# Quantised feed-forward of a two-layer transformer: layer norm's moments moved, scales of x and hid merged, order of work rewritten

## Chip, cores, metric

One NeuronCore of one Trainium2 chip. The metric is the device time of one execution in microseconds. Engines are called PE (TensorE), DVE (VectorE), ACT (ScalarE), POOL (GpSimd) and SP (SyncE, which issues DMAs).

## What is computed

Two layers over 8192 tokens (128 sequences of 64) of 128 numbers. Each layer adds cross attention and a feed-forward to x. Layer 0's feed-forward is a mixture of 64 experts; layer 1's is a dense one whose inputs and weights are rounded to the FP4 grid in blocks of 16. Cut to what matters here:

```
x = x + tanh(g_xattn[0]) * attention0(layernorm(x), ctx, mask)
x = x + tanh(g_ffn[0])   * experts(layernorm(x))
x = x + tanh(g_xattn[1]) * attention1(layernorm(x), ctx)
x = x + tanh(g_ffn[1])   * ffn(layernorm(x))

layernorm(x) = (x - mean) / sqrt(var + 1e-5)
ffn(x)       = fp4(silu(fp4(x) @ fp4(w_gate).T) * (fp4(x) @ fp4(w_up).T)) @ fp4(w_down).T
fp4(x)       : per block of 16, scale = max(max|x| / 6, 1e-12);
               x / scale rounded to 0, .5, 1, 1.5, 2, 3, 4, 6 (with sign), times scale
```

## The kernel before

x stays in SBUF as x_all: 128 partitions x 64 tiles (T) x 128 numbers, a tile being 128 tokens. The kernel runs phases one after the other: setup, attention of layer 0, tables and experts, attention of layer 1 (attention_phase(..., 1), with the gather of the experts' rows in it), and at last ffn_phase. Every phase is a software pipeline: each engine runs body(s) for steps s = 0 to LAST (run_steps; the middle steps in a loop unrolled by four), and lag(s, l) says that a piece of work of item s - l belongs to step s. Within a step the order of the lines in body is the order of the engine's queue. Engines wait on semaphores by count; an Event holds the count that a step and a number within the step stand for. Instructions of one engine that depend on each other wait on semaphores as well.

**Attention of layer 1** (step = one tile). POOL's body1 (line 372) issues six indirect gathers per tile (line 380) and, every second step, a power for two tiles (power, line 346, written L351). DVE's body (line 827) norms the tile (norm_first), waits for the gathered rows and adds them six times (add_up, L659), and between those adds takes the row maxima of the scores (L853), builds k_sb (L868) and finishes attention for an older tile (L884, L898, L909, L915). L915 writes the finished tile into x_all, lag z + 3 = 7.

**ffn_phase** (line 1580; step = two tiles, NP = 32 pairs). Before, layer norm was in it: DVE's bn_stats (L1781), bn_aggr (L1790), f_var (L1798), POOL's power (L1683), DVE's shift (L1771), ACT's normalisation into f_xn (L1740). x is then quantised (256 numbers per partition, 16 blocks), transposed (L1721), copied by ACT (L1750), multiplied with gate and up weights (L1715). ACT makes silu (L1746), DVE the product f_hid (L1777), which is quantised too (704 numbers, 44 blocks), transposed (L1728), copied (L1755, L1758), multiplied with w_down (L1706), and DVE adds the result to x_all (L1806). SP stores it.

Quantising is: largest absolute value of a block (largest, L1484), scale (L1497), reciprocal (L1500), t = x * inv (L1503), the exponent's bits of t as c (L1507), c = max(c, 1) * 1.5 * 2^22 (L1510), then t + c, minus c, times scale. Adding and subtracting c is the rounding. For x these last three run on POOL (round_off, L1516, L1518, L1520). For f_hid the addition is DVE's (L1802), the other two POOL's (L1692, L1694). In a step DVE takes h and x alternately in each of these passes (quantise); h has lag 4, x lag 1, the final add lag 6.

```
t + c  : c = 1.5 * 2^22 * max(2^e, 1), with 2^e the power of two below |t|
```

## Time and profile before

| | |
|---|---|
| median of 3 runs | 1821.45 us (1817.0 to 1822.61) |
| profiled execution, its own time | 1819.3 us |
| its span | 1817.6 us |
| PE busy | 1394.5 us (77%) |
| DVE busy | 1401.2 us (77%) |
| POOL busy | 1148.1 us (63%) |
| ACT busy | 750.1 us (41%) |
| DVE's tenths in the last 6 of 40 slices (from 1545 us) | 9 9 9 9 9 7 |

The profile lists instructions with start and duration in microseconds. In groups by form the columns are line, engine, operation, output<-input with shapes (partitions x numbers), count | busy us, mean ns of one | idle us before them and what ended it. In brackets of a timeline stands how long the engine was idle before the instruction and what released it. A duration of a DVE or POOL instruction includes time in which the instruction was issued and could not go on, so busy is not the same as working. Names of tiles are those of the program with the layer's or buffer's number left out; f_ tiles belong to ffn_phase.

### The profile page before, as it was taken

The page shows a single profiled execution, that of the slowest core. Times are in us where ns is not written, and L with a number is a line of the kernel's source. Part 1 is how long each engine was busy: PE and PEld are TensorE (multiplying, and loading weights), DVE is VectorE, ACT ScalarE, POOL GpSimd, SP SyncE. Part 2 cuts the span into 40 slices and gives each one's busy share as a digit, 9 for nine tenths or more (in the row PEclk, how much of TensorE's full clock was granted, in tenths as well). Part 3 has the DMA queues.
Part 4 walks back from the last instruction along what each step waited for, and adds up shares of the span by engine and source line. Part 5 has one row for each costly group of instructions (what it writes and reads, how often), then busy time and mean ns, then how long its engine had stood idle before and what let it go on. Part 6 is the DMA issues. An engine that isn't in the chain of part 4 may idle for free. (4 is left out here: it accounts for less than half of the span.)

```text
span 1817.6 us, 45911 instructions
## 1 busy us (share of the span) xinstructions
PE 1394.5 (77%) x11754; PEld 974.5 (54%) x11755; DVE 1401.2 (77%) x4640; ACT 750.1 (41%) x1835; POOL 1148.1 (63%) x1257
## 2 busy tenths in 40 slices
PE   3988888888883918999992578888877786677666
PEld 1655555555552517888881345555544454455445
DVE  5687877877876518888885677787777776999997
ACT  1555455455451204555551244433444344333332
POOL 2017777777776763444445777777777761788885
PEclk9999899899895859999996687777888778888998
DMA  5412222222211945777772222222222220000000
GB/s 175 114 25 66 64 60 64 61 59 65 64 54 41 277 123 158 214 217 218 217 209 78 64 67 65 65 62 65 64 65 64 63 56 7 9 15 17 14 17 21
DMA packets 218821, 155.53 MB, mean 86 GB/s; under 512 B 93955, under 2 KB 201861, under 8 KB 217861
## 3 DMA queue, kind: packets, MB, share of 16 engines
q0 software_dynamic: 31744, 65.08, 12.2%
q1 hardware_dynamic: 116724, 46.18, 9.4%
q10 hardware_dynamic: 70288, 43.52, 8.2%
q8 instruction: 28, 0.46, 0.1%
q14 instruction: 37, 0.30, 0.1%
HBM read 87.55 MB, written 67.11 MB: 85 GB/s over the span
## 5 line engine op out<-in xcount | busy, mean ns | idle before, releaser
L380 POOL DMA_INDIRECT rows<-rows_out,slot x384 | 370.1, 964 | 131.1 <-issue 106.3
L368 POOL DMA_INDIRECT rows_in<-to_send,slot x324 | 315.6, 974 | 105.7 <-issue 104.8
L449 PEld LDWEIGHTS pt_ps<-const_sb,probs 128*128 128x128 f32 x1024 | 118.1, 151 | 229.3 <-issue 223.0
L449 PE MATMUL pt_ps<-const_sb,probs 128*128 128x128 f32 x1024 | 179.6, 302 | 66.2 <-ACT probs_t L582 65.3
L659 DVE SCALAR_TENSOR_TENSOR x_all<-rows,weights,x_all 128x128 f32 (+1 forms) x384 | 133.4, 347 | 121.3 <-DMA rows<-rows_out,slot 118.6
L1252 POOL DMA_DIRECT2D xin<-rows_in x224 | 120.8, 539 | 164.0 <-issue 152.0
L853 DVE TENSOR_REDUCE neg_max<-score_ps 128x8 bf16<-128x512 f32 x256 | 169.5, 685 | 34.0 <-PE score_ps L416 33.0
L612 ACT ACTIVATE probs<-score_ps 128x512 f32<-128x512 f32 x256 | 142.8, 595 | 113.5 <-PE score_ps L426 110.3
L416 PE MATMUL score_ps<-k_sb,q_sb 64*64 64x512 f32 x1024 | 179.0, 778 | 0.0
L490 PE MATMUL b_ps<-v_sb,probs_t 128*64 128x18 f32 x4096 | 171.3, 218 | 6.3 <-ACT probs_t L602 0.2
L490 PEld LDWEIGHTS b_ps<-v_sb,probs_t 128*64 128x64 f32 x4096 | 146.5, 143 | 39.6 <-issue 22.7
L582 ACT ACTIVATE probs_t<-pt_ps 128x512 f32<-128x512 f32 x128 | 76.4, 597 | 175.3 <-PE pt_ps L449 175.2
L1265 PE MATMUL gu_ps<-wgu_sb,xt_sb 128*128 x896 | 131.9, 291 | 3.4 <-ACT xt_sb L1306 1.9
L1355 DVE COPY wd_now<-wd_sb 64x128 f32 x448 | 106.5, 238 | 30.6 <-issue 24.9
L351 POOL TENSOR_TENSOR rstd<-var_eps,minus_half 128x2 f32<-128x2 f32 x64 | 46.7, 730 | 125.4 <-DVE var_eps L641 125.0
L1265 PEld LDWEIGHTS gu_ps<-wgu_sb,xt_sb 128*128 128x128 f32 x896 | 110.6, 194 | 21.2 <-issue 14.9
L426 PE MATMUL score_ps<-neg_max,ident_b 128*128 128x512 bf16 x256 | 92.2, 416 | 34.0 <-DVE neg_max L853 33.8
L1706 PE MATMUL f_y_ps<-w_dn,f_hqt 128*128 128x128 f32 (+1 forms) x384 | 62.4, 323 | 69.2 <-DVE x_all L1806 65.3
L602 ACT ACTIVATE probs_t<-pt_ps 128x512 f32<-128x512 f32 x128 | 76.4, 597 | 50.3 <-PE pt_ps L449 47.2
L1706 PEld LDWEIGHTS f_y_ps<-w_dn,f_hqt 128*128 128x128 f32 (+1 forms) x384 | 55.7, 228 | 76.8 <-issue 41.3
L1273 PE MATMUL xt_ps<-const_sb,xin 128*128 128x128 f32 x448 | 68.6, 277 | 35.2 <-DMA xin<-rows_in 35.2
L868 DVE SCALAR_TENSOR_TENSOR k_sb<-proj_ps,bk_sb,const_sb 128x512 f32<-128x512 f32 x128 | 95.3, 747 | 0.0
(237 smaller groups left out, 3294.4 us busy)
## 6 DMA issues: line engine op xcount, KB each, us to landing
...
cx<-in_ctx SPq DMA_DIRECT2D x256, 64.0 KB
...
```

Of the source, the lines that this page charges most:

```text
L368: pool.indirect_dma_start(M["rows_in"][:, :], bass.IndirectOffsetOnAxis(ap=slot[:, s.k % 4, j:j + 1], axis=0), to_send[:, s.k % 4, :], Non ...
L380: pool.indirect_dma_start(rows[:, s.k % 2, j, :], None, M["rows_out"][:, :], bass.IndirectOffsetOnAxis(ap=slot4[:, s.k % 4, j:j + 1], axis ...
L416: mm = pe.matmul(score_ps[64 * c:64 * c + 64, b, r, :], q_sb[half, b ^ 1, 64 * c:64 * c + 64], k_sb[half, b ^ 1, c, :, :], start=(layer == ...
L449: mm = pe.transpose(pt_ps[:, c, :], probs[:, (s.k - 1) % 2, (4 * r + c) * P:(4 * r + c + 1) * P], ident)
L490: mm = pe.matmul(PV[64 * c:64 * c + 64, 18 * g:18 * g + 18], probs_t[:, (s.k) % 2, g, 64 * c:64 * c + 64], v_sb[:, (s.k - 2) % 4, c, g, :, ...
L612: nc.scalar.activation(probs[:, b, 512 * r:512 * r + 512], score_ps[:, b, r, :], ACT.Exp)\
L659: v.scalar_tensor_tensor(out=xt, in0=rows[:, b, n - 1, :], scalar=at_tile(M["weights"], t)[:, n - 1:n], in1=xt, op0=ALU.mult, op1=ALU.add) ...
L853: v.tensor_reduce(neg_max[:, b, HH * r:HH * r + HH], score_ps[:, b, r, :].rearrange("p (h k) -> p h k", k=S), AX_X, ALU.max, negate=True). ...
L1252: pool.dma_start(xin[:, s.k % 4, u, :], M["rows_in"][bass.ds(r, P), :])\
L1265: mm = pe.matmul(gu_ps[:, b, u, :], xt_sb[:, b ^ 1, u, :], wgu[:, bass.ds(e, 1), :].rearrange("p a d -> p (a d)"), start=True, stop=True)
L1355: ins = v.tensor_copy(wd_sb[rows, b, u // 2, :], wd[rows, bass.ds(e, 1), :].rearrange("p a d -> p (a d)"))
L1706: mm = pe.matmul(y_ps[:, P * u:P * u + P], hqt[0:f1 - f0, b ^ 1, u, j, :], w_dn[0:f1 - f0, j, :], start=(j == 0), stop=(j == 2))
```

## The change

Moments. DVE takes mean and variance of a finished tile in attention of layer 1 (moments_out, one step after the tile's L915, ahead of the wait for gathered rows) and copies them to mv1. The power 1/sqrt(var + eps) of the first 48 tiles is one POOL instruction in step T of that phase, that of the last 16 one at the start of ffn_phase; the shifts likewise on DVE, ACT's first normalisation needing only the first 48. Layer 1's attention gets one more step.

Rounding constant. The mask keeps only two bits of t's exponent (0x40800000), and c is then made by one ACT pass, c * 1.25 * 2^22 + 1.25 * 2^22, in place of DVE's maximum and product.

Merging. Scale, reciprocal, mask and ACT's pass are taken over h and x of a step in one instruction each (60 blocks, 960 numbers). Largest value and t stay separate. The buffers amax, scale, inv, t, c and q hold both, h first.

Orders and lags. x is now lag 0, its transpose 1, gate and up 2, f_hid 3, the addition t + c of h (h_sum, DVE) and POOL's two h passes 4, h's transpose 5, down 6, the final add 7, the store 8. On POOL h goes ahead of x in a step, on DVE the order is f_hid, h_sum, final add, largest h, largest x, scale, reciprocal, t of h, t of x, mask. PE's order is h's transposes, gate and up, x's transposes, down (before: down, gate and up, x's transposes, h's). ACT's is normalisation, h's copies, silu, x's copy, the constant (before: normalisation, silu, x's copy, h's copies). The buffers that hold moments in ffn_phase are gone.

```diff
+REST = 3 * T // 4
+def first_moments(v, M, lo, hi):
+    return v.tensor_scalar(M["var0"][:, lo:hi, :], M["mv1"][:, lo:hi, 1:2], EPS, None, ALU.add)
+def first_shifts(v, M, lo, hi):
+    return v.scalar_tensor_tensor(out=M["mean0"][:, lo:hi, :], in0=M["mv1"][:, lo:hi, 0:1], scalar=-1.0,
+                                  in1=M["rstd0"][:, lo:hi, :], op0=ALU.mult, op1=ALU.mult)
...
-    tail = PLACE + 2 - (4 - 1) if layer == 0 else z + 3
+    tail = PLACE + 2 - (4 - 1) if layer == 0 else z + 4
...
+            moments = ev("moments", z + 4, per=3)
...
             def body1(s):
+                if s.const and s.s == T:
+                    pool.wait_ge(M["var_done"], 1)
+                    nc.gpsimd.tensor_tensor(M["rstd0"][:, 0:REST, :], M["var0"][:, 0:REST, :],
+                                            M["minus_half"][:, 0:1].unsqueeze(1).to_broadcast([P, REST, 1]),
+                                            ALU.pow).then_inc(M["rstd_done"], 1)
                 if lag(s, ln_lag + 1) and (s.k - ln_lag) % 2 == 0:
...
+            def moments_out(s):
+                b = s.k % 2
+                if lag(s, z + 4):
+                    t = s.back(z + 4)
+                    dve.wait_ge(added.sem, added.count(s.back(1), 2))
+                    apart()
+                    v.bn_stats(stats_out[:, b, :], at_tile(x_all, t)).then_inc(moments.sem, 1)
+                    dve.wait_ge(moments.sem, moments.count(s, 1))
+                    apart()
+                    v.bn_aggr(mv_out[:, b, :], stats_out[:, b, :]).then_inc(moments.sem, 1)
+                    dve.wait_ge(moments.sem, moments.count(s, 2))
+                    v.tensor_copy(at_tile(M["mv1"], t), mv_out[:, b, :]).then_inc(moments.sem, 1)
+                if s.const and s.s == T:
+                    dve.wait_ge(moments.sem, moments.count(s.back(1)))
+                    first_moments(v, M, 0, REST).then_inc(M["var_done"], 1)
+                if s.const and s.s == LAST:
+                    dve.wait_ge(M["rstd_done"], 1)
+                    first_shifts(v, M, 0, REST).then_inc(M["shift_done"], 1)
+                    dve.wait_ge(moments.sem, moments.count(s))
...
                 routing(s, 2)
+                if layer == 1:
+                    moments_out(s)
                 add_up(s, 1)
...
+TOP_BITS = 0x40800000
+STEP_ONE = 1.25 * 2.0 ** 22
...
+    LAST = NP - 1 + 8
...
+        xn_c = ev("f_xn_c", 0)
+        x_q, h_q = ev("f_x_q", 0, 2), ev("f_h_q", 3, 2)
+        both_q, magic = ev("f_both_q", 0, 3, 3), ev("f_magic", 0, 1, 3)
+        x_end, h_sum, h_end = ev("f_x_end", 0, 3), ev("f_h_sum", 4), ev("f_h_end", 4, 2)
+        xt, xt_c = ev("f_xt", 1), ev("f_xt_c", 1)
+        gu, silu = ev("f_gu", 2, 2), ev("f_silu", 2)
+        hid_c = ev("f_hid_c", 3)
+        ht, ht_c = ev("f_ht", 5), ev("f_ht_c", 5)
+        down, x_done = ev("f_down", 6), ev("f_x_done", 7)
+        stored = Slots([sem(f"f_st{j}") for j in range(2)], 8, NP - 1 + 8)
...
+        def both(s):
+            return (0 if lag(s, 3) else HB), (HB + XB if lag(s, 0) else HB)
...
         @block.gpsimd
         def _(pool):
             def body(s):
                 b = s.k % 2
+                if lag(s, 4):
+                    pool.wait_ge(h_sum.sem, h_sum.count(s))
+                    nc.gpsimd.tensor_tensor(h_blocks(q, b ^ 1), h_blocks(q, b ^ 1), h_blocks(c, b ^ 1), ALU.subtract)\
+                        .then_inc(h_end.sem, 1)
+                    pool.wait_ge(h_end.sem, h_end.count(s, 1))
+                    pool.wait_ge(ht.sem, ht.count(s.back(1)))
+                    nc.gpsimd.tensor_tensor(in_blocks(hq[:, b, :, :]), h_blocks(q, b ^ 1), each(scale, b ^ 1, 0, HB),
+                                            ALU.mult).then_inc(h_end.sem, 1)
                 if lag(s, 0):
-                    pool.wait_ge(ln.sem, ln.count(s))
-                    nc.gpsimd.tensor_tensor(rstd[:, b, :, :], var_eps[:, b, :, :],
-                                            M["minus_half"][:, 0:1].unsqueeze(1).to_broadcast([P, 2, 1]),
-                                            ALU.pow).then_inc(rs.sem, 1)
-                for a in x_arrays(s):
+                    pool.wait_ge(magic.sem, magic.count(s))
+                    nc.gpsimd.tensor_tensor(x_blocks(q, b), x_blocks(t, b), x_blocks(c, b), ALU.add)\
+                        .then_inc(x_end.sem, 1)
+                    pool.wait_ge(x_end.sem, x_end.count(s, 1))
+                    nc.gpsimd.tensor_tensor(x_blocks(q, b), x_blocks(q, b), x_blocks(c, b), ALU.subtract)\
+                        .then_inc(x_end.sem, 1)
+                    pool.wait_ge(x_end.sem, x_end.count(s, 2))
                     pool.wait_ge(xt.sem, xt.count(s.back(1)))
-                    round_off(nc.gpsimd, pool, a)
-                for a in h_arrays(s):
-                    pool.wait_ge(ht.sem, ht.count(s.back(1)))
-                    pool.wait_ge(a.sem, a.count(7))
-                    nc.gpsimd.tensor_tensor(a.r, a.r, a.c, ALU.subtract).then_inc(a.end.sem, 1)
-                    pool.wait_ge(a.end.sem, a.end.count(s, 1))
-                    nc.gpsimd.tensor_tensor(a.out, a.r, a.each_scale, ALU.mult).then_inc(a.end.sem, 1)
+                    nc.gpsimd.tensor_tensor(in_blocks(xq[:, b, :, :]), x_blocks(q, b), each(scale, b, HB, HB + XB),
+                                            ALU.mult).then_inc(x_end.sem, 1)
+            pool.wait_ge(M["var_done"], 2)
+            nc.gpsimd.tensor_tensor(rstd[:, REST:T, :], M["var0"][:, REST:T, :],
+                                    M["minus_half"][:, 0:1].unsqueeze(1).to_broadcast([P, T - REST, 1]),
+                                    ALU.pow).then_inc(M["rstd_done"], 1)
             run_steps(pool, (8, NP), LAST, body)
...
+                if s.within(magic.first, magic.last):
+                    lo, hi = both(s)
+                    act.wait_ge(both_q.sem, both_q.count(s))
+                    nc.scalar.activation(c[:, b, lo:hi, :], c[:, b, lo:hi, :], ACT.Identity, bias=step_one[:, 0:1],
+                                         scale=STEP_ONE).then_inc(magic.sem, 1)
...
-                h, x = h_arrays(s), x_arrays(s)
-                if lag(s, 1):
-                    dve.wait_ge(rs.sem, rs.count(s.back(1)))
-                    dve.wait_ge(xn_c.sem, xn_c.count(s.back(2)))
-                    v.scalar_tensor_tensor(out=shift[:, b ^ 1, :, :], in0=mv[:, b ^ 1, :, 0:1], scalar=-1.0,
-                                           in1=rstd[:, b ^ 1, :, :], op0=ALU.mult, op1=ALU.mult).then_inc(shift_c.sem, 1)
-                if lag(s, 4):
+                if lag(s, 3):
                     dve.wait_ge(silu.sem, silu.count(s.back(1)))
                     dve.wait_ge(gu.sem, gu.count(s.back(1)))
-                    dve.wait_ge(hq_c.sem, hq_c.count(s.back(1), 4))
+                    dve.wait_ge(h_q.sem, h_q.count(s.back(1)))
                     v.tensor_tensor(hid[:, :, :], sg[:, b ^ 1, :, :], u_ps[:, :, 0:F], ALU.mult).then_inc(hid_c.sem, 1)
-                if lag(s, 0):
-                    own_wait(dve, idle)
-                    for u in range(2):
-                        ins = v.bn_stats(stats[:, u, :], one(s, u))
-                    ins.then_inc(ln.sem, 1)
-                for a in h:
-                    dve.wait_ge(hq_end.sem, hq_end.count(s.back(2)))
-                    largest(v, dve, a)
-                if lag(s, 0):
-                    dve.wait_ge(ln.sem, ln.count(s, 1))
-                    own_wait(dve, idle)
-                    for u in range(2):
-                        ins = v.bn_aggr(mv[:, b, u, :], stats[:, u, :])
-                    ins.then_inc(ln.sem, 1)
-                for a in x:
-                    dve.wait_ge(xq_end.sem, xq_end.count(s.back(2)))
-                    largest(v, dve, a)
-                if lag(s, 0):
-                    dve.wait_ge(ln.sem, ln.count(s, 2))
-                    dve.wait_ge(rs.sem, rs.count(s.back(2)))
-                    v.tensor_scalar(var_eps[:, b, :, :], mv[:, b, :, 1:2], EPS, None, ALU.add).then_inc(ln.sem, 1)
-                quantise(v, dve, h + x)
-                for a in h:
-                    dve.wait_ge(a.sem, a.count(6))
-                    v.tensor_tensor(a.r, a.t, a.c, ALU.add).then_inc(a.sem, 1)
-                if lag(s, 6):
-                    dve.wait_ge(down.sem, down.count(s))
-                    x2 = two(s.back(6))
+                if lag(s, 4):
+                    dve.wait_ge(magic.sem, magic.count(s.back(1)))
+                    dve.wait_ge(h_end.sem, h_end.count(s.back(1)))
+                    v.tensor_tensor(h_blocks(q, b ^ 1), h_blocks(t, b ^ 1), h_blocks(c, b ^ 1), ALU.add)\
+                        .then_inc(h_sum.sem, 1)
+                if lag(s, 7):
+                    dve.wait_ge(down.sem, down.count(s.back(1)))
+                    x2 = two(s.back(7))
                     v.scalar_tensor_tensor(out=x2, in0=y_ps[:, 0:2 * P].rearrange("p (u d) -> p u d", d=D),
                                            scalar=M["tanh_g"][:, 3:4], in1=x2, op0=ALU.mult, op1=ALU.add)\
                         .then_inc(x_done.sem, 1)
+                if s.within(both_q.first, both_q.last):
+                    lo, hi = both(s)
+                    if lag(s, 3):
+                        dve.wait_ge(hid_c.sem, hid_c.count(s))
+                        dve.wait_ge(both_q.sem, both_q.count(s.back(2)))
+                        v.tensor_reduce(amax[:, b, 0:HB], in_blocks(hid[:, :, :]), AX_X, ALU.max,
+                                        apply_absolute_value=True).then_inc(h_q.sem, 1)
+                    if lag(s, 0):
+                        dve.wait_ge(xn_c.sem, xn_c.count(s))
+                        dve.wait_ge(both_q.sem, both_q.count(s.back(2)))
+                        v.tensor_reduce(amax[:, b, HB:hi], in_blocks(xn[:, :, :]), AX_X, ALU.max,
+                                        apply_absolute_value=True).then_inc(x_q.sem, 1)
+                    dve.wait_ge(h_q.sem, h_q.count(s, 1))
+                    dve.wait_ge(x_q.sem, x_q.count(s, 1))
+                    dve.wait_ge(h_end.sem, h_end.count(s.back(1)))
+                    dve.wait_ge(x_end.sem, x_end.count(s.back(2)))
+                    v.tensor_scalar(scale[:, b, lo:hi], amax[:, b, lo:hi], 1.0 / 6.0, 1e-12, ALU.mult, ALU.max)\
+                        .then_inc(both_q.sem, 1)
+                    dve.wait_ge(both_q.sem, both_q.count(s, 1))
+                    v.reciprocal(inv[:, b, lo:hi], scale[:, b, lo:hi]).then_inc(both_q.sem, 1)
+                    dve.wait_ge(both_q.sem, both_q.count(s, 2))
+                    if lag(s, 3):
+                        v.scalar_tensor_tensor(out=h_blocks(t, b), in0=in_blocks(hid[:, :, :]), scalar=BELOW,
+                                               in1=each(inv, b, 0, HB), op0=ALU.mult, op1=ALU.mult).then_inc(h_q.sem, 1)
+                    if lag(s, 0):
+                        v.scalar_tensor_tensor(out=x_blocks(t, b), in0=in_blocks(xn[:, :, :]), scalar=BELOW,
+                                               in1=each(inv, b, HB, hi), op0=ALU.mult, op1=ALU.mult).then_inc(x_q.sem, 1)
+                    dve.wait_ge(h_q.sem, h_q.count(s))
+                    dve.wait_ge(x_q.sem, x_q.count(s))
+                    v.tensor_scalar(c[:, b, lo:hi, :].bitcast(I32), t[:, b, lo:hi, :].bitcast(I32), TOP_BITS, None,
+                                    ALU.bitwise_and).then_inc(both_q.sem, 1)
+            first_moments(v, M, REST, T).then_inc(M["var_done"], 1)
+            v.memset(step_one[:, :], STEP_ONE).then_inc(M["shift_done"], 1)
+            dve.wait_ge(M["rstd_done"], 2)
+            first_shifts(v, M, REST, T).then_inc(M["shift_done"], 1)
...
```

## Rows read from the trace of the kernel before

**Rows 1.** Windows by stage: the last phase's steady part.
```profile
core 0: us, PE busy (x) PEld busy (x) DVE busy (x) ACT busy (x) POOL busy (x), PEclk, DMA share, GB/s
1563.00:1779.00 216.00, 149.73 (x718) 110.90 (x719) 216.00 (x545) 74.09 (x155) 186.91 (x156) 0.89 0.05 15
```

**Rows 2.** The instruction group that writes f_hid.
```profile
engine op xcount: duration ns min/median/max, first and last start us, forms
L1777 DVE TENSOR_TENSOR f_hid<-f_sg,f_u_ps x32: 872/874/889, 1546.5 to 1801.7; 128x704 f32<-128x704 f32 x32
```

**Rows 3.** Timeline of one steady step, DVE and POOL.
```profile
1660.74 1.30 POOL L1516 TENSOR_TENSOR f_xt<-f_xt 128x256 f32<-128x256 f32 x1 [0.88 <-DVE f_xt L1510]
...
1661.38 0.47 DVE L1806 SCALAR_TENSOR_TENSOR x_all<-f_y_ps,tanh_g,x_all 128x256 f32 x1
...
1661.99 0.87 DVE L1777 TENSOR_TENSOR f_hid<-f_sg,f_u_ps 128x704 f32<-128x704 f32 x1
...
1662.12 0.73 POOL L1518 TENSOR_TENSOR f_xt<-f_xt 128x256 f32<-128x256 f32 x1
...
1662.93 0.62 POOL L1520 TENSOR_TENSOR f_xq<-f_xt,f_xk 128x256 f32<-128x256 f32 x1
1663.18 0.86 DVE L1484 TENSOR_REDUCE f_hk<-f_hid 128x44 f32<-128x704 f32 x1
...
1663.51 1.67 POOL L1692 TENSOR_TENSOR f_ht<-f_ht 128x704 f32<-128x704 f32 x1
...
1664.12 0.38 DVE L1484 TENSOR_REDUCE f_xk<-f_xn 128x16 f32<-128x256 f32 x1
...
1664.42 0.78 DVE L1798 TENSOR_SCALAR f_var<-f_mv 128x2 f32<-128x2 f32 x1
...
1665.26 1.39 POOL L1694 TENSOR_TENSOR f_hq<-f_ht,f_hk 128x704 f32<-128x704 f32 x1
...
1665.79 1.60 DVE L1503 SCALAR_TENSOR_TENSOR f_ht<-f_hid,f_hk 128x704 f32<-128x704 f32 x1
...
1667.31 0.41 DVE L1503 SCALAR_TENSOR_TENSOR f_xt<-f_xn,f_xk 128x256 f32<-128x256 f32 x1
...
1669.72 0.47 DVE L1806 SCALAR_TENSOR_TENSOR x_all<-f_y_ps,tanh_g,x_all 128x256 f32 x1
```

**Rows 4.** Timeline of the ramp, around POOL's first wait.
```profile
1552.10 0.89 DVE L1802 TENSOR_TENSOR f_ht<-f_ht 128x704 f32<-128x704 f32 x1
1552.33 1.26 POOL L1516 TENSOR_TENSOR f_xt<-f_xt 128x256 f32<-128x256 f32 x1 [2.45 <-DVE f_xt L1510]
1552.90 0.71 DVE L1771 SCALAR_TENSOR_TENSOR f_shift<-f_mv,f_rstd 128x2 f32<-128x2 f32 x1
```

**Rows 5.** Groups by form, 1595 to 1761 us.
```profile
L1755 ACT ACTIVATE f_hqt<-f_h_ps 128x512 f32<-128x512 f32 x21 | 12.5, 597 | 14.0 <-PE f_h_ps L1728 14.0
...
L1507 DVE TENSOR_SCALAR f_ht<-f_ht 128x704 int32<-128x704 int32 x20 | 10.3, 514 | 0.0
...
L1500 DVE RECIPROCAL f_hk<-f_hk 128x44 f32<-128x44 f32 x20 | 8.6, 428 | 0.0
...
L1507 DVE TENSOR_SCALAR f_xt<-f_xt 128x256 int32<-128x256 int32 x20 | 5.6, 281 | 0.0
...
L1497 DVE TENSOR_SCALAR f_hk<-f_hk 128x44 f32<-128x44 f32 x20 | 3.5, 173 | 0.0
```

**Rows 6.** Timeline: ScalarE's first pass of the last phase.
```profile
1535.54 0.88 ACT L1740 ACTIVATE f_xn<-x_all,f_shift,f_rstd 128x128 f32<-128x128 f32 x2 [5.04 <-DVE f_shift L1771]
```

**Rows 7.** Groups of POOL: the power in bulk of layer 0.
```profile
L387 POOL TENSOR_TENSOR rstd<-var,minus_half 128x56 f32<-128x56 f32 x1 | 9.3, 9267 | 0.7 <-POOLq L943 0.7
```

**Rows 8.** Timeline of POOL, the drain of layer 1.
```profile
1498.10 0.74 POOL L351 TENSOR_TENSOR rstd<-var_eps,minus_half 128x2 f32<-128x2 f32 x1 [7.52 <-DVE var_eps L641]
```

**Rows 9.** Groups of DVE, 1100 to 1490 us of layer 1.
```profile
L659 DVE SCALAR_TENSOR_TENSOR x_all<-rows,weights,x_all 128x128 f32 x286 | 99.2, 347 | 77.3 <-DMA rows<-rows_out,slot 75.4
...
L633 DVE BATCH_NORM_STATS2 stats<-x_all 128x6 f32 x48 | 14.0, 291 | 0.0
...
L637 DVE BATCH_NORM_AGGREGATE mean_var<-stats 128x2 f32<-128x6 f32 x48 | 8.7, 182 | 0.0
```

**Rows 10.** Timeline of DVE: the shortest wait for gathered rows that I found.
```profile
1466.65 0.38 DVE L659 SCALAR_TENSOR_TENSOR x_all<-rows,weights,x_all 128x128 f32 x1 [0.71 <-DMA rows<-rows_out,slot]
```

124 lines of the change are left out of this document (54 added, 70 removed).

## Prediction

> **What bounds the kernel now.** I read the windows by stage first. In the last phase (1563 to 1779 us) VectorE (DVE) is busy 216.00 of 216.00 us and GpSimd (POOL) 186.91 [rows 1]. The product f_hid appears once per pair of tiles, 32 times from 1546.5 to 1801.7 [rows 2]; that is 31 intervals of 8.23 us on average. One steady step runs from the residual add at 1661.38 to the next at 1669.72, 8.34 us [rows 3].
>
> A busy share of 100% does not say that DVE works all that time, so next I read the durations inside that step. The TENSOR_SCALAR of f_var writes two numbers and takes 0.78 us; it ends at 1665.20, just after POOL's L1692 (1663.51 + 1.67 = 1665.18). The h product L1503 takes 1.60 us, where 0.89 would be in keeping with the other passes over 704 elements; POOL's L1694 ends at 1666.65, and L1503 ends 0.74 later [rows 3]. It holds in the other direction too: POOL's L1516 takes 1.30 us, though the same number of elements takes 0.73 in L1518 [rows 3]. In rows 4 its cause is seen: DVE's two-input add L1802 runs to 1552.99, L1516 has been waiting since 1552.33 and ends at 1553.59, and the tiny DVE instruction issued at 1552.90, behind L1802, takes 0.71 us and ends at 1553.61. So GpSimd's passes exclude DVE's instructions with two SBUF inputs and its TENSOR_SCALARs; one waits till the other is done. And **an instruction of POOL that waits goes ahead of the next one of DVE**, even where DVE's follows without a gap. Reductions, and DVE instructions that read PSUM, run beside POOL (f_hk's reduction at 1663.18 and f_hid at 1661.99 overlap POOL's passes at normal length) [rows 3]. Hence the step is a chain through one shared resource: POOL's five passes from 1661.44 (0.60 before L1516's end) to 1666.65, 5.2 us, then DVE's excluding passes, 3.1 us; together 8.3.
>
> **The last phase, part by part.** Removed from each step: two bn_stats, two bn_aggr, f_var (0.78, nearly all of it waiting), shift, POOL's power of two elements, the h and x passes with max and multiply (L1510), and the separate scales, reciprocals and masks of x. DVE's own work falls by more than 2 us, but POOL's five large passes stay: 0.73 + 0.73 + 0.62 + 1.67 + 1.39 = 5.14 us [rows 3]. What is left of DVE that excludes them is h_sum, scale, two products and the mask.
>
> Prices of the merged forms over 60 blocks (960 elements): the mask costs 514 ns for 704 elements and 281 for 256 [rows 5], so 0.65 for 960. The reciprocal has 428 ns for 44 [rows 5], at most 0.58 for 60; I take 0.56. The scale has 173 ns for 44 [rows 5], 0.18 for 60. The ScalarE pass has no row: 597 ns for 512 elements [rows 5] gives 1.12 in proportion, and not under 0.9 with a fixed part taken off; with a bias I take 1.07. Each dependent instruction starts about 0.03 after the end before it, 0.11 later than an independent one, which starts some 0.08 before that end. Four links are now single that were interleaved between h and x, so merging costs about as much as it saves. The Trainium skill ("Perfetto Trace Analysis", section Optimizing Scalar/DVE Operations) says that grouping into larger operations helps a saturated engine, at about 60 ns of access overhead each; by that the three merges would give 0.18 us a step, by the rows about nothing. No term below uses it.
>
> Now the steady step by hand, with 0 where the mask of the last step ends. ScalarE's pass ends at 1.11. f_hid (to 0.80) hides most of it. h_sum waits for it, with about 0.1 for the handover: 1.22 to 2.11. POOL's x add is released by the same pass and ends behind h_sum at 2.69 (0.58 behind DVE's end, as in [rows 3, 4]), its subtraction runs 2.77 to 3.50. DVE meanwhile does the residual add (to 2.50), the h reduction (to 3.28) and the x reduction (to 3.58), all beside POOL. The scale takes 3.61 to 3.79, POOL's x product ends at 4.29, the reciprocal at 4.38. The h product takes 4.41 to 5.30. POOL's h subtraction, waiting since 4.37, then goes ahead: 6.83. The x product gets in between: 7.12. POOL's h product has been waiting: 8.37. Only then the mask: **8.90**. Then POOL has nothing to do until the ScalarE pass is over again, because its h work is gone and its x work waits for that pass. That is the mechanism I expect: 5.1 us of POOL, of which DVE's non-excluding work covers little beyond x, and 1.7 us in which POOL idles. If POOL wins the first near tie (x add ahead of h_sum), the same list gives 8.95; if it wins the second (x product ahead of scale) 8.8 to 8.9. So the period is 8.8 to 9.0, against 8.34.
>
> The number of intervals stays 31 (f_hid lags 3 steps now, 4 before). The first, from a step without h_sum, is about 5.5. The following 28 carry x and h: 28 x 8.90 = 249.2, less 0.6 since the first three have no residual add. The last two, with h alone (h subtraction beside reduction, one wait of 0.6 at the scale, one of 0.8 at the product), take about 6.45 each. Together 267.0, against 1801.7 - 1546.5 = 255.2 [rows 2]: **+11.8**.
>
> **Ramp and tail.** At the start the first xn no longer has to wait for the moments; before, it came at 1535.54 [rows 6], now perhaps 1534.7. But DVE waits for POOL's power over 16 tiles before its first step. POOL took 9.27 us for 56 elements [rows 7] and 0.74 for 2 [rows 8]: in proportion 2.9 for 16, and I take 3.5, since a first element may cost more. So DVE starts on x at about 1538.5, 2 us later than before. Steps 1 and 2 have the ScalarE pass queued behind the copy of xq's transpose, so it waits for POOL and PE; the lag shorter by one pays for that. I put the first f_hid at 1548.7: **+2.2**, between 0 and +4. At the tail, the last f_hid is followed by one more ScalarE pass (0.82) with its handovers and by two waits for POOL, the h sum coming in the step after: **+2.3**, between 0 and +4.
>
> **Layer 1.** It gains one bn_stats (291 ns), one bn_aggr (182) [rows 9] and a copy of two numbers (taken like the small scale of [rows 5], 0.17) per tile, about 0.7 us with the waits on each other. They stand before the wait for the gathered rows. Behind that wait are queued the row adds, both row maxima (TensorE's shift waits for them) and k_sb. In that wait DVE idles 75.4 us over 47 tiles, 1.6 on average [rows 9], down to 0.71 [rows 10]. So I cost them at nothing; with that cover gone they would cost 64 x 0.7 = 45. Some tiles exceed it by a tenth: bound 0 to +4, taken +0.5 together with the last tile's moments. The power over 48 tiles costs about 8 us by [rows 7, 8] and begins near 1490.5 on POOL, which idled for 7.52 us before its last power at 1498.10 [rows 8]; it may push that by 0.7, and the xn that uses it is normalised only in the next step. Nothing.
>
> The sum: 11.8 + 2.2 + 2.3 + 0.5 = +16.8. The profiled span of 1817.6 becomes 1834.4, its own time of 1819.3 becomes 1836. The median of 1821.45 lies 2.15 above the profiled execution; it becomes **1838**. A measurement here can tell about 0.3%, 5.5 us.
>
> **Rivals.** (a) *DVE keeps the port over its products and mask.* Then x's product follows h's at once (5.63), POOL's h subtraction ends at 7.16, the mask at 7.69, and POOL's h product runs under the ScalarE pass until 8.94, so that h_sum comes at 1.28: period 7.75. 28 x 1.15 = 32 us less than above: 1806, faster. For it: every passage is a matter of 0.03 to 0.08 us, and the shared resource would be in use almost throughout. Against it: 0.71 us of the instruction in [rows 4]. It decides from there: every step in which POOL's h product comes before the mask loses 1.15 us. Chance 0.20. (b) *A mixture*, some handovers per step or some steps going one way, period 8.1 to 8.5, 1816 to 1827: 0.16. (c) *DVE's own work is the bound.* Without waits its list is 6.3 us a step; 28 x 2.6 = 73 less than the forecast, 1765. Against it are all waits in [rows 3]. The same section of the Trainium skill says that offloading to ScalarE may make sense where DVE is saturated, which is this outcome; it warns of GpSimd sharing in the next sentence. Chance 0.03. (d) *Layer 1 pays*: the added work is partly behind the landed rows, +10 on top of the forecast, 1848: 0.05. Forecast as worked out, 1830 to 1846: 0.56.
>
> **Chances.** Slower by over 0.3%: the forecast, (d) and a small part of (b), 0.62. Within: 0.10. Faster: (a), (c) and the rest of (b), 0.28. The range 1804 to 1846 takes in (a), (b) and the forecast with the bounds of ramp, tail and layer 1. The forecast's own is 1830 to 1846.
>
> **What would show it.** In the after-profile: f_hid every 8.9 us; the x product at about 1.8 to 1.9 us instead of 0.41 and the mask at about 1.8 instead of 0.65, as they wait for POOL; POOL with an idle of 1 to 2 us before its x add, released by ScalarE; h_sum released by ScalarE. A mask of 0.65 us with f_hid every 7.8 would show (a). Layer 1's gathers should keep their spacing, and DVE's idle before the gathered rows should fall by 0.7. The forecast is wrong if the first handover rule does not hold between large passes, or if the ScalarE pass is much shorter than 0.9.

## The result

The changed kernel takes 1835.86 us (median of 5 runs, 1832.06 to 1840.28) against 1821.45 of before (5 runs too, with the range given above); the ratio is 1.0087, 95% interval 1.0065 to 1.0109. It is slower by 14.4 us by the medians and 15.8 by the ratio, where +16.8 was forecast. A ratio here is an estimate of its own and not the quotient of the two medians, so the two can differ by about a tenth of a per cent. Its profiled execution took 1838.5 us, span 1836.9; that is 19.3 more than the profiled span of before. Where those 19.3 lie is read from the starts of the same instructions in both traces:

| stretch | before | after | difference | forecast |
|---|---|---|---|---|
| up to layer 1's first row add | 979.04 | 980.85 | +1.8 | 0 |
| from there to its last residual add | 553.64 | 554.19 | +0.55 | +0.5 |
| to the first f_hid | 13.81 | 16.20 | +2.4 | +2.2 |
| 31 intervals of f_hid | 255.16 | 265.02 | +9.9 | +11.8 |
| last f_hid to the end of the span | 15.95 | 20.64 | +4.7 | +2.3 |

The first row is not the change's: nothing ahead of layer 1 differs in the program, and in the profiles of the experiments that point lies anywhere from 976.5 to 982.7. The other four rows add up to 17.5.

The window of the last phase in the profile after, to be set beside [rows 1]:

```profile
core 0: us, PE busy (x) PEld busy (x) DVE busy (x) ACT busy (x) POOL busy (x), PEclk, DMA share, GB/s
1563.00:1779.00 216.00, 151.39 (x669) 104.29 (x670) 202.99 (x244) 91.32 (x173) 150.92 (x123) 0.85 0.04 14
```

DVE is still busy 203 of 216 us though it has far less to do (244 instructions instead of 545). POOL, whose five large passes are the same, fell from 186.91 to 150.92, above all because the power of two elements is gone, which was counted busy for 1.6 us in every step before:

```profile
1666.60 1.60 POOL L1683 TENSOR_TENSOR f_rstd<-f_var,minus_half 128x2 f32<-128x2 f32 x1
```

It waits there for DVE's h product, which ends at 1667.39 [rows 3], and ends 0.81 us after it. But DVE's x product, issued at 1667.31 while the power waits, takes its usual 0.41 us [rows 3]. So the prediction's rule that a waiting instruction of POOL goes ahead of DVE's next one is seen for POOL's large passes and not for this small one. The groups by form of the steady part (line, engine, operation, output<-input and shapes, count | busy us, mean ns | idle us before, releaser) show what the passes cost now:

```profile
L1859 DVE SCALAR_TENSOR_TENSOR f_t<-f_hid,f_inv 128x704 f32<-128x704 f32 x19 | 35.3, 1855 | 0.7
L1722 POOL TENSOR_TENSOR f_hq<-f_q,f_scale 128x704 f32<-128x704 f32 x19 | 33.8, 1780 | 2.2 <-POOL f_q L1718 1.4
...
L1862 DVE SCALAR_TENSOR_TENSOR f_t<-f_xn,f_inv 128x256 f32<-128x256 f32 x19 | 25.7, 1351 | 0.0
L1726 POOL TENSOR_TENSOR f_q<-f_t,f_c 128x256 f32<-128x256 f32 x20 | 25.1, 1258 | 47.7 <-ACT f_c L1811 47.7
...
L1811 ACT ACTIVATE f_c<-f_c,f_step_one 128x960 f32<-128x960 f32 x20 | 21.9, 1095 | 63.4 <-DVE f_c L1866 63.4
...
L1866 DVE TENSOR_SCALAR f_c<-f_t 128x960 int32<-128x960 int32 x19 | 12.5, 660 | 0.7
L1853 DVE TENSOR_SCALAR f_scale<-f_amax 128x60 f32<-128x60 f32 x19 | 12.5, 659 | 0.7
```

The h product takes 1855 ns and the x product 1351, where 890 and 420 are their lengths without a wait (seen in e4 below); POOL sits idle 47.7 us, 2.4 a step, until ScalarE's constant is there. And one step of the timeline, DVE and POOL with ScalarE's pass, as [rows 3] shows it for before:

```profile
1689.34 0.89 DVE L1829 TENSOR_TENSOR f_q<-f_t,f_c 128x704 f32<-128x704 f32 x1 [0.36 <-ACT f_c L1811]
1689.38 1.44 POOL L1726 TENSOR_TENSOR f_q<-f_t,f_c 128x256 f32<-128x256 f32 x1 [2.18 <-ACT f_c L1811]
...
1691.70 0.62 POOL L1733 TENSOR_TENSOR f_xq<-f_q,f_scale 128x256 f32<-128x256 f32 x1
1691.78 0.59 DVE L1853 TENSOR_SCALAR f_scale<-f_amax 128x60 f32<-128x60 f32 x1
...
1692.28 1.67 POOL L1718 TENSOR_TENSOR f_q<-f_q,f_c 128x704 f32<-128x704 f32 x1
...
1692.97 1.73 DVE L1859 SCALAR_TENSOR_TENSOR f_t<-f_hid,f_inv 128x704 f32<-128x704 f32 x1
...
1694.03 1.91 POOL L1722 TENSOR_TENSOR f_hq<-f_q,f_scale 128x704 f32<-128x704 f32 x1
...
1694.62 1.60 DVE L1862 SCALAR_TENSOR_TENSOR f_t<-f_xn,f_inv 128x256 f32<-128x256 f32 x1
...
1696.26 0.66 DVE L1866 TENSOR_SCALAR f_c<-f_t 128x960 int32<-128x960 int32 x1
1696.94 0.89 DVE L1825 TENSOR_TENSOR f_hid<-f_sg,f_u_ps 128x704 f32<-128x704 f32 x1
1696.95 1.09 ACT L1811 ACTIVATE f_c<-f_c,f_step_one 128x960 f32<-128x960 f32 x1 [2.00 <-DVE f_c L1866]
...
1698.12 0.72 POOL L1726 TENSOR_TENSOR f_q<-f_t,f_c 128x256 f32<-128x256 f32 x1 [2.18 <-ACT f_c L1811]
```

Read it as a chain. h_sum (1689.34) goes first, POOL's x addition behind it ends at 1690.82. POOL subtracts (1690.90 to 1691.63), and its x product (1691.70) starts 0.08 us before DVE's scale (1691.78), which waits for it. POOL's h subtraction comes next, DVE's h product waits until 1693.95 and ends at 1694.70. POOL's h product has been waiting since 1694.03 and goes ahead, so that the x product, issued at 1694.62, takes 1.60. The mask is free. Then ScalarE's pass (1.09 us), and POOL has nothing from 1695.94 to 1698.12. From f_hid's start at 1696.94 to that of the step before lie 8.8 us: the intervals settle at 8.74 to 8.88, mean of the 28 that carry x and h 8.79, against 8.34 before.

The step shown is of the commonest kind, 13 of the 28. The kinds differ by who wins a near tie, two instructions of DVE and POOL that are issued within about 0.1 us of each other. From the fourth step on the kinds repeat in a pattern of four steps. In one of four POOL's x addition is first (as the last line above shows, 1698.12); h_sum then takes 1.43 us, the scale 1.42 and the x product 0.41. In another one of four the scale is free (0.19) and the h product takes 2.27. The intervals hardly differ, so the means in the groups above are mixtures of three kinds. The first three full steps are of a fourth kind, in 8.53 to 8.56 us and still without a residual add; there the h product is free (0.89) and two instructions wait:

```profile
1561.53 1.89 DVE L1862 SCALAR_TENSOR_TENSOR f_t<-f_xn,f_inv 128x256 f32<-128x256 f32 x1
1563.53 1.65 DVE L1866 TENSOR_SCALAR f_c<-f_t 128x960 int32<-128x960 int32 x1
```

### The profile page after: what moved, and what is told of

It reads as the page before. It is cut to its first block and busy times, and to the rows that moved or that the text cites. A ratio compares the mean times of both kernels' runs of the same rounds, so it can differ in the third digit from the quotient of the medians.

```text
span 1836.9 us, 45770 instructions
## 1 busy us (share of the span) xinstructions
PE 1414.7 (77%) x11754; PEld 981.0 (53%) x11755; DVE 1433.2 (78%) x4494; ACT 777.7 (42%) x1870; POOL 1130.8 (62%) x1227
## 5 line engine op out<-in xcount | busy, mean ns | idle before, releaser
L623 ACT ACTIVATE probs_t<-pt_ps 128x512 f32<-128x512 f32 x128 | 76.4, 597 | 50.8 <-PE pt_ps L470 47.7
L644 DVE TENSOR_SCALAR xn<-x_all,mean_var,rstd 128x128 f32 (+1 forms) x128 | 44.9, 350 | 56.9 <-POOL rstd L367 49.3
L1758 PE MATMUL f_g_ps<-w_gu,f_xqt 128*128 128x352 f32 x128 | 65.8, 653 | 28.6 <-issue 23.2
```

## The experiments

The experiments ran on three chips, each beside runs of the kernel before on the same chip; the ratio is to those, and medians of different chips are not to be compared directly. The mean interval is that of f_hid over the 28 steps that carry h and x (last minus first start, less the first interval and the last two).

| kernel | median us | before on the same chip, us | ratio to before, 95% interval | f_hid every |
|---|---|---|---|---|
| before | 1821.45 | | 1 | 8.34 |
| after | 1835.86 | 1821.45 | 1.0087 (1.0065 to 1.0109) | 8.79 |
| e1_hold_product | 1826.99 | 1822.75 | 1.0010 (0.9993 to 1.0028) | 8.34 |
| e2_xn_psum | 1827.21 | 1822.75 | 1.0020 (1.0005 to 1.0035) | 8.36 |
| e3_moments_only | 1824.96 | 1822.75 | 1.0008 (0.9994 to 1.0021) | 8.36 |
| e4_pool_one_block | 1763.14 (one run) | 1823.94 | | 6.32 |
| e5_constant_on_dve | 1829.22 | 1822.75 | 1.0031 (1.0013 to 1.0048) | 8.50 |
| e6_both_psum | 1817.68 | 1823.94 | 0.9965 (0.9946 to 0.9984) | 8.09 |
| e7_amax_psum | 1798.04 | 1823.94 | 0.9868 (0.9848 to 0.9889) | 7.34 |
| e8_amax_psum_hold | 1792.61 | 1823.94 | 0.9821 (0.9793 to 0.9849) | 7.22 |
| e9_late_shifts | 1839.54 | 1826.54 | 1.0068 (1.0041 to 1.0095) | 8.79 |
| e10_all | 1791.07 | 1826.54 | 0.9804 (0.9782 to 0.9825) | 7.19 |

### Is it DVE's work or the exclusion? One part alone, and POOL's work taken away

e3: the kernel before, with only the moments moved. Its ffn_phase loses all of the following per step, and POOL's power of two elements with it, and takes rstd0 and mean0 as the change does:

```diff
-                if lag(s, 1):
-                    ...
-                    v.scalar_tensor_tensor(out=shift[:, b ^ 1, :, :], ...).then_inc(shift_c.sem, 1)
-                        ins = v.bn_stats(stats[:, u, :], one(s, u))
-                        ins = v.bn_aggr(mv[:, b, u, :], stats[:, u, :])
-                    v.tensor_scalar(var_eps[:, b, :, :], mv[:, b, :, 1:2], EPS, None, ALU.add).then_inc(ln.sem, 1)
```

> The kernel before with one part of the change alone: moments taken in layer 1, powers in bulk, shifts from there. It takes bn_stats, bn_aggr, f_var and shift from each step of the last phase, 1.4 us of DVE time by their starts in the trace. Handover theory: POOL's five passes (5.2 us) and DVE's excluding passes (3.1 us) are untouched, so f_hid stays at 8.3 us per step and the time within 0.3% of 1821 us, plus 0 to 2 for the start. Rival (DVE's busy time is its work and bounds the step): f_hid every 6.9 us, 1821 - 43 = 1778 us.

Measured: 1.0008, f_hid every 8.36. 1.4 us of DVE's time per step were taken away and nothing came of it; the rival had 6.9. The groups by form show where they went:

```profile
L1547 DVE SCALAR_TENSOR_TENSOR f_ht<-f_hid,f_hk 128x704 f32<-128x704 f32 x21 | 35.1, 1671 | 0.0
...
L1541 DVE TENSOR_SCALAR f_hk<-f_hk 128x44 f32<-128x44 f32 x20 | 26.8, 1338 | 0.0
```

The h product is as long as before (1.67 us, and 1.60 in [rows 3]), and the scale of h, 173 ns in [rows 5], now does the waiting that f_var did: DVE arrives earlier and waits longer for POOL. This settles that the gain that the first part of the change seems to offer was never on the path.

e4: after, POOL's passes on the first block only.

```diff
-                    nc.gpsimd.tensor_tensor(x_blocks(q, b), x_blocks(t, b), x_blocks(c, b), ALU.add)\
+                    nc.gpsimd.tensor_tensor(x_blocks(q, b)[:, 0:1, :], x_blocks(t, b)[:, 0:1, :], x_blocks(c, b)[:, 0:1, :], ALU.add)\
```

(and so the other four)

> The changed kernel with POOL's five passes of the last phase cut to the first block of 16 numbers each (the rounding of all other blocks is left out); all waits stay. It measures what DVE and ScalarE alone need per step. Handover theory: DVE's list without waiting for POOL, f_hid every 6.3 us, h product 0.89, x product 0.42, mask 0.66, scale 0.2; time about 1836 - 29 x 2.5 = 1763 us. Rival (DVE's passes are slow by themselves in their new forms, or the chain through ScalarE's pass is the bound): f_hid stays above 8 us.

Measured: 1763.14 us, f_hid every 6.32, and DVE's groups by form at the lengths they have by themselves:

```profile
L1859 DVE SCALAR_TENSOR_TENSOR f_t<-f_hid,f_inv 128x704 f32<-128x704 f32 x19 | 16.9, 892 | 0.7
...
L1862 DVE SCALAR_TENSOR_TENSOR f_t<-f_xn,f_inv 128x256 f32<-128x256 f32 x19 | 8.0, 419 | 0.0
...
L1853 DVE TENSOR_SCALAR f_scale<-f_amax 128x60 f32<-128x60 f32 x19 | 3.7, 193 | 0.7
```

So of the 8.79 us, 6.3 are DVE's list with ScalarE's pass, and 2.5 go with POOL's work. The durations account for them: h product, x product and scale are 0.96, 0.93 and 0.47 us shorter here, 2.4 together. So it is waits inside DVE's instructions, and not slow new forms of them. The 6.3 are also the period that rival (c) of the prediction had. This run shortens POOL's passes as well as what they exclude; that the wait comes of exclusion is shown by the next three.

### Who makes the wait: operands moved to PSUM

e2: ScalarE writes xn into PSUM, and the x transposes share the banks of the h transposes.

```diff
-        t_ps = ps("f_t_ps", [P, 512])
+        xn_ps = ps("f_xn_ps", [P, 512])
+        xn = xn_ps[:, 0:2 * P].rearrange("p (u d) -> p u d", d=D)
...
-                        mm = pe.transpose(t_ps[:, P * u:P * u + P], xq[:, b ^ 1, u, :], ident)
+                    pe.wait_ge(ht_c.sem, ht_c.count(s))
+                        mm = pe.transpose(h_ps[:, u, 3 * P:4 * P], xq[:, b ^ 1, u, :], ident)
```

> The changed kernel with ScalarE writing xn into a PSUM bank of its own (the x transposes move into the spare columns of the bank of the h transposes for it). DVE's x product then has one SBUF input. Handover theory: it no longer waits behind POOL's h subtraction, the mask is already waiting when that ends and goes before POOL's h product, which runs under ScalarE's pass: x product 0.45 us instead of 1.35, f_hid every 7.5 to 7.7 us, 1836 - 29 x 1.2 = 1801 us (1797 to 1806). Rival (the work of DVE bounds the step and waits are small): no change, 1836 us.

Measured: the x product takes 0.41 us as expected, but f_hid comes every 8.36, not 7.6, and the ratio is 1.0020. The expectation missed. The first line is the mask at the end of a step of the common kind (8.28 us, three of four), the others are the step after it, of the rarer kind (8.91 us, one of four):

```profile
1688.34 1.39 DVE L1869 TENSOR_SCALAR f_c<-f_t 128x960 int32<-128x960 int32 x1
...
1693.65 1.67 POOL L1719 TENSOR_TENSOR f_q<-f_q,f_c 128x704 f32<-128x704 f32 x1
...
1693.96 1.41 DVE L1856 TENSOR_SCALAR f_scale<-f_amax 128x60 f32<-128x60 f32 x1
...
1695.97 1.64 DVE L1862 SCALAR_TENSOR_TENSOR f_t<-f_hid,f_inv 128x704 f32<-128x704 f32 x1
...
1697.53 0.41 DVE L1865 SCALAR_TENSOR_TENSOR f_t<-f_xn_ps,f_inv 128x256 f32<-128x256 f32 x1
```

The expectation had the mask ahead of POOL's h product. In three of four steps POOL's h product, held up by DVE's h product, goes first, and the mask takes 1.39 us instead of 0.66. In the fourth the scale is issued 0.31 behind POOL's h subtraction (1693.96 against 1693.65) and waits 1.2 us, and the h product waits too. The exclusion held, the place of the wait did not: a step has several near ties, and which one is lost changes when another is moved.

e6 puts f_hid into PSUM as well, e7 the largest values too:

```diff
+        hid = u_ps[:, :, 0:F]
+        amax = u_ps[:, 0, F:F + 2 * (HB + XB)].rearrange("p (a n) -> p a n", a=2)
...
+                if lag(s, 2):
+                    pe.wait_ge(h_q.sem, h_q.count(s))
+                    pe.wait_ge(both_q.sem, both_q.count(s, 1))
+                    for u in range(2):
+                        mm = pe.matmul(u_ps[:, u, 0:F], xqt[:, b ^ 1, u, :], w_gu[:, F:2 * F], start=True, stop=True)
```

(e6 is without the second and the fifth line)

> As e2_xn_psum, and DVE writes f_hid over f_u_ps in PSUM too (TensorE makes u last in its step and waits for the h product for it). Now neither product has two SBUF inputs; h_sum, scale and mask still exclude POOL. With POOL's x addition first, as seen in e2, the scale still waits behind the h subtraction (1.4 us) and the mask behind or before the h product. Handover theory: h product about 0.95 to 1.0 us instead of 1.64, f_hid every 7.3 to 8.0 us, 1827 - 29 x 0.8 = 1804 us (1798 to 1813). Rival (the wait only moves to the next excluding pass in full): 8.4 us as in e2, 1827 us.

> As e6_both_psum, and the largest values are kept in spare columns of f_u_ps, so that the scale's TENSOR_SCALAR reads PSUM. If it is the form with both operands in SBUF that excludes POOL, the scale runs beside the h subtraction: 0.2 us instead of 1.4, f_hid every 7.0 to 7.8 us, 0 to 20 us faster than e6. If every TENSOR_SCALAR excludes POOL whatever it reads: scale stays at 1.4 us, time as e6.

Measured for e6: 0.9965, f_hid every 8.09 and 1818 us, outside the expected 7.3 to 8.0 and 1798 to 1813, between the expectation and its rival (8.4 us, 1827 us). DVE's groups by form in e6:

```profile
L1866 DVE TENSOR_SCALAR f_scale<-f_amax 128x60 f32<-128x60 f32 x15 | 21.4, 1428 | 0.5
...
L1872 DVE SCALAR_TENSOR_TENSOR f_t<-f_u_ps,f_inv 128x704 f32<-128x704 f32 x15 | 13.4, 892 | 0.5
```

The h product is down to 892 ns, from 1738 on average in e2 (1595 to 1761 us), but the scale takes 1428 for 60 numbers, where e2's took 752: most of the wait moved to another instruction that excludes POOL. In e7 the same TENSOR_SCALAR, with its input in PSUM, runs beside POOL's h subtraction:

```profile
L1881 DVE TENSOR_SCALAR f_c<-f_t 128x960 int32<-128x960 int32 x17 | 16.4, 967 | 0.6
...
L1868 DVE TENSOR_SCALAR f_scale<-f_u_ps 128x60 f32<-128x60 f32 x17 | 3.8, 221 | 0.6
```

221 ns instead of 1428, f_hid every 7.34, 0.9868. Between e6 and e7 lie (0.9965 - 0.9868) x 1821 = 18 us by the ratios and 19.6 by the medians, the upper end of the 0 to 20 that were expected. What is left waits at the mask, 967 ns against 660.

The Trainium skill ("SBUF — State Buffer", section Who interferes with whom) says that a DVE instruction with two SBUF inputs contends with a GpSimd instruction that reads SBUF, that tensor_scalar can enter a two-port mode that contends too, and that a DVE instruction with at most one SBUF input, outside the two-port modes, does not. These runs agree, each with one input moved to PSUM: 1351 to 410 ns for the x product (after to e2), 1738 to 892 for the h product (e2 to e6), 1428 to 221 for the scale (e6 to e7).

### Order: POOL held back, and the constant on DVE

e1 adds one wait to the changed kernel:

```diff
                     pool.wait_ge(ht.sem, ht.count(s.back(1)))
+                    pool.wait_ge(both_q.sem, both_q.count(s))
                     nc.gpsimd.tensor_tensor(in_blocks(hq[:, b, :, :]), h_blocks(q, b ^ 1), ...
```

> The changed kernel with one wait more: POOL's h product waits until DVE's mask of the same step is done. Handover theory (GpSimd's passes and DVE's two-input and TENSOR_SCALAR passes exclude each other, whoever waits goes next): the mask no longer queues behind the h product (saves 1.25 us of a step), the h product then runs under ScalarE's constant pass, and h_sum of the next step waits for it about 0.3 us longer: f_hid every 8.1 us instead of 8.8, time about 1836 - 29 x 0.7 = 1815 us. Rival (the step is a chain through ScalarE's pass and POOL's work, so that holding POOL back only delays it): f_hid every 9 us or more, 1840 us or more.

Measured: 1.0010, f_hid every 8.34; faster than the changed kernel by (1.0087 - 1.0010) x 1821 = 14 us by the ratios, or 10 by the medians (+4.2 over its before instead of +14.4), with nothing but a wait added. The 31 intervals of f_hid in the profiles are 13.0 us shorter. The products are short now (0.89 and 0.42), and POOL's h product runs under ScalarE's pass. About 0.25 us a step of the expected gain are missing:

```profile
1693.38 0.73 POOL L1727 TENSOR_TENSOR f_q<-f_t,f_c 128x256 f32<-128x256 f32 x1
1693.45 1.40 DVE L1830 TENSOR_TENSOR f_q<-f_t,f_c 128x704 f32<-128x704 f32 x1 [0.59 <-POOL f_hq L1723]
...
1696.10 1.67 POOL L1718 TENSOR_TENSOR f_q<-f_q,f_c 128x704 f32<-128x704 f32 x1
...
1696.40 1.42 DVE L1854 TENSOR_SCALAR f_scale<-f_amax 128x60 f32<-128x60 f32 x1
```

Since h_sum waits for POOL's h product (its input buffer), POOL's x addition (1693.38) comes 0.07 us before it, h_sum is late, and the scale is issued 0.30 behind the h subtraction and waits 1.2 us.

e8 adds the same wait to e7, where neither scale nor products can wait.

> As e7_amax_psum, and POOL's h product waits for the mask of its step as in e1_hold_product. Handover theory: only h_sum can wait for POOL; the mask is 0.66 us; h_sum of the next step starts about 1.5 us after the mask: f_hid every 7.3 to 7.5 us, about 1795 us, faster than both kernels. Rival (holding POOL back costs more than the mask's wait, as half of e1's gain was missing): slower than e7.

Measured: 0.9821, f_hid every 7.22, steady from step to step (7.11 to 7.26) where e7's went from 6.63 to 9.16. The only waits left on DVE are h_sum's and, 0.6 us a step, f_hid's for TensorE's u:

```profile
L1845 DVE TENSOR_TENSOR f_q<-f_t,f_c 128x704 f32<-128x704 f32 x17 | 22.9, 1346 | 0.7
...
L1882 DVE TENSOR_SCALAR f_c<-f_t 128x960 int32<-128x960 int32 x17 | 11.2, 660 | 0.6
```

In the last phase the wait gained more than it cost: the 31 intervals took 220.4 us instead of 224.4, against its rival. The 95% intervals of e7 and e8 overlap, so the gain is read from that stretch of the profiles and not from the medians; the profiled execution of e8 as a whole was the longer one (1797.93 against 1791.09), by 9.5 us that lie ahead of the last phase.

e5 gives the constant back to DVE:

```diff
-                    nc.scalar.activation(c[:, b, lo:hi, :], c[:, b, lo:hi, :], ACT.Identity, bias=step_one[:, 0:1],
-                                         scale=STEP_ONE).then_inc(magic.sem, 1)
...
+                    v.tensor_scalar(c[:, b, lo:hi, :], c[:, b, lo:hi, :], 1.0, MAGIC, ALU.max, ALU.mult)\
+                        .then_inc(magic.sem, 1)
```

(The mask keeps all bits of the exponent again.)

> The changed kernel with the constant made by DVE again (mask of all exponent bits, then maximum and product over all 60 blocks), no ScalarE pass. DVE does 0.65 us more per step. Handover theory: h_sum and POOL's x addition no longer wait until 1.2 us after the mask but start 0.7 to 1.5 us after it, so POOL idles less: f_hid every 8.5 us, 1836 - 9 = 1827 us (1822 to 1834). Rival (DVE's work is the bound): f_hid every 9.4 us, 1855 us.

Measured: f_hid every 8.50, ratio 1.0031: 8 us faster than the changed kernel by the medians, each taken over its before, and 10 by the ratios, with 0.66 us more of DVE work in every step. So the ScalarE pass, which relieves DVE, is a loss here by itself. The size came out as expected, the reason did not: POOL is idle before its x addition for 2.55 us a step (51.0 over 20, 1595 to 1761 us), not less than the 2.39 of the changed kernel (45.5 over 19). What changed is DVE's waits:

```profile
1666.54 1.49 DVE L1848 TENSOR_SCALAR f_scale<-f_amax 128x60 f32<-128x60 f32 x1
...
1670.19 0.41 DVE L1857 SCALAR_TENSOR_TENSOR f_t<-f_xn,f_inv 128x256 f32<-128x256 f32 x1
```

h_sum no longer waits for ScalarE (0.36 us) or POOL, the x product takes 0.41 us in every step and the h product 1.60 on average instead of 1.85; against that stand a scale of 1.44 instead of 0.70 and the 0.66 of work.

### The ramp

```diff
             v.memset(step_one[:, :], STEP_ONE).then_inc(M["shift_done"], 1)
-            dve.wait_ge(M["rstd_done"], 2)
-            first_shifts(v, M, REST, T).then_inc(M["shift_done"], 1)
...
+                if s.const and s.s == 2:
+                    dve.wait_ge(M["rstd_done"], 2)
+                    first_shifts(v, M, REST, T).then_inc(M["shift_done"], 1)
```

> The changed kernel with the shifts of the last 16 tiles moved from before DVE's first step into its step 2, so that DVE doesn't stand still while POOL takes the power of 16 (2.89 us in the trace of the changed kernel). Theory of the ramp (that wait costs 2.0 us of the 2.4 that the ramp lost): from layer 1's last residual add to the first f_hid 14.2 us instead of 16.2, time 1834 us. Rival (POOL's power delays POOL's first x passes just as much, so that nothing is won): 16.2 us and 1836 us.

The timeline of the changed kernel, from layer 1's last residual add to the first f_hid, with POOL's power of 16 and the shifts that wait for it:

```profile
1535.04 0.35 DVE L959 SCALAR_TENSOR_TENSOR x_all<-o_sb,tanh_g,x_all 128x128 f32<-128x128 f32 x1
...
1537.17 2.89 POOL L1736 TENSOR_TENSOR rstd<-var,minus_half 128x16 f32<-128x16 f32 x1 [34.70 <-DVE var L196]
1540.10 0.17 DVE L201 SCALAR_TENSOR_TENSOR mean<-mv,rstd 128x16 f32<-128x16 f32 x1 [3.01 <-POOL rstd L1736]
...
1551.24 0.89 DVE L1825 TENSOR_TENSOR f_hid<-f_sg,f_u_ps 128x704 f32<-128x704 f32 x1 [1.83 <-PE f_u_ps L1758]
```

and of e9:

```profile
1540.27 0.35 DVE L959 SCALAR_TENSOR_TENSOR x_all<-o_sb,tanh_g,x_all 128x128 f32<-128x128 f32 x1
...
1553.22 0.89 DVE L1825 TENSOR_TENSOR f_hid<-f_sg,f_u_ps 128x704 f32<-128x704 f32 x1 [0.71 <-PE f_u_ps L1758]
```

16.20 us became 12.95, shorter even than before (13.81): the wait for the power cost 3.25 us, more than the expected 2.0. The same edit between e8 and e10 takes this stretch from 16.89 to 13.30. In the whole time it is not seen clearly: the ratio of 1.0068 against 1.0087 has overlapping intervals.

e10 is e8 with this edit of e9.

> e8_amax_psum_hold with the late shifts of e9_late_shifts: f_hid every 7.2 us as there, ramp 0 to 2 us shorter, 1791 us (1787 to 1795).

Measured: 1791.07 us, 0.9804 (0.9782 to 0.9825), 2% faster than before, and by the ratios 2.8% faster than the changed kernel. It keeps the moments in layer 1, the bulk powers and the merged forms, and takes away most of the waits. What those three parts are worth in it was not tested; no run has the PSUM operands and the added wait without them.

## Why the prediction was right, and where its steps were off

**What bounds the kernel.** Held. The exclusion between POOL's passes and DVE's, read from [rows 3, 4], is shown by e2, e6 and e7, and e3 shows that DVE's 100% in [rows 1] was in part waiting: 1.4 us of work removed, nothing gained.

**The steady step.** 8.90 was forecast, 8.79 measured. The forecast's order is that of the first three full steps (x product 1.89 us, mask 1.65, scale and h product free). From the fourth on it does not come back. In 13 of the 28 steps the list holds up to the scale, and the second near tie goes to POOL, a case that the prediction priced at 8.8 to 8.9; in 6 the first tie goes to POOL, priced at 8.95. In the 6 steps in which both ties go to DVE, as in the forecast, POOL's h subtraction still runs ahead of the h product, which takes 2.27. The list in the prediction had that step wrong by its own rule: it lets the subtraction wait from 4.37 and the h product start at 4.41, with nothing using the shared resource after 4.29. So the waits are in other places than foretold: the x product was to take 1.8 to 1.9 us and the mask 1.8, the scale to be free; measured were, on average, h product 1.86, x product 1.35, scale 0.66, and the mask free at 0.66. That the period came out close in spite of this is because the sum of the waits is nearly the same, about 2.7 us in the list and 2.5 measured, whichever instruction pays for POOL's passes. POOL's idle before its x addition was put at 1.7 us and is 2.4. The ScalarE pass was taken at 1.07 and took 1.095, the mask at 0.65 and took 0.66, the reciprocal at 0.56 and took 0.528.

**The intervals.** +11.8 forecast, +9.9 measured: the 28 steps took 246.1 us instead of 248.6 (249.2 less 0.6), the first 5.3 instead of 5.5, the last two 6.8 each instead of 6.45.

**Ramp.** +2.2 against +2.4; e9 shows that the cause is the one named, and larger than its price (3.25 us instead of 2). Something else pays 0.86 of it back, the 13.81 of before against 12.95; the prediction named the shorter lag, which no run changed alone.

**Tail.** The term that was mis-sized: +2.3 against +4.7. The list after the last f_hid (mask ends 6.5 us later, as foreseen) left out TensorE's new order:

```profile
1816.26 0.88 DVE L1825 TENSOR_TENSOR f_hid<-f_sg,f_u_ps 128x704 f32<-128x704 f32 x1
...
1822.19 0.53 DVE L1866 TENSOR_SCALAR f_c<-f_t 128x704 int32<-128x704 int32 x1
...
1827.82 1.54 PE L1750 MATMUL f_h_ps<-const_sb,f_hq 128*128 128x128 f32 x6
...
1829.16 2.61 PE L1771 MATMUL f_y_ps<-w_dn,f_hqt 128*128 128x128 f32 x12
...
1831.81 0.48 DVE L1834 SCALAR_TENSOR_TENSOR x_all<-f_y_ps,tanh_g,x_all 128x256 f32<-128x256 f32 x1 [3.29 <-PE f_y_ps L1771]
...
1832.44 1.57 PE L1771 MATMUL f_y_ps<-w_dn,f_hqt 128*128 128x128 f32 x12 [0.67 <-DVE x_all L1834]
```

The h transposes of the last pair (1827.82) now go ahead of the down product of the pair before it (1829.16, 2.61 us), whose result has to be added at 1831.81 before the last down product may start at 1832.44, though its input was ready at 1830.27. Before, down came first in the step. The input of the last down product is ready 14.0 us after the last f_hid, against 11.5 before; that is 2.5 of the 4.7, near the 2.3 of the forecast. The other 2.2 are the wait for the product before it, read from this timeline; no run changed the order alone. The size of that wait varies: it is 1.45 us in e9 and 1.3 in e2, with the same order, where the product before the last takes 1.89 and 1.75 us instead of 2.61. And part of the difference to before may be none of the change's. e3, with TensorE's old order and no ScalarE pass, has a tail of 18.05, 2.1 more than before, and 1.3 of it is its last down product, 1.60 us in before:

```profile
1813.73 2.93 PE L1749 MATMUL f_y_ps<-w_dn,f_hqt 128*128 128x128 f32 x12 [0.95 <-ACT f_hqt L1806]
```

In e3 TensorE was granted a clock of 0.50 (the 1.2 GHz level) there, 1811.4 to 1816.7; before, it had 0.94 in 1811.2 to 1815.0. Both followed a stretch at 0.50 with a down product of 2.90.

**Layer 1.** +0.5 against +0.55. The added moments are paid out of the wait for gathered rows, as [rows 9] let expect; in the same window it fell from 75.4 us to 33.4, 0.9 a tile where 0.7 was foretold:

```profile
L680 DVE SCALAR_TENSOR_TENSOR x_all<-rows,weights,x_all 128x128 f32 x287 | 99.6, 347 | 37.7 <-DMA rows<-rows_out,slot 33.4 <-issue 1.6
```

With the same program in this stretch it takes 553.2 to 554.5 us in the profiles of after, e2 to e7, where TensorE's mean granted clock in the stretch is 0.76 or 0.77, and 555.9 to 558.8 in those of e10, e8, e9 and e1, where it is 0.74 or 0.75. The 45 us that the work would cost uncovered are absent, but a scatter of 5 us is ten times the difference, so the match of 0.5 and 0.55 is luck.

**The total.** That +16.8 lies so near the 17.5 of the profiles is partly luck as well: the intervals were 1.9 us over, the tail 2.4 under.

**Rivals.** (a) did not occur by itself, but POOL's h product behind the mask is what e1 and e8 enforce, and there it pays: 0.45 us a step in e1 where (a) had 1.15, since other ties shift. (c) has the period of e4, with POOL's work nearly taken away; in the changed kernel it did not occur, nor did (d).
